# Moving VectorE's two variance aggregations one slot on, behind the next state's scans, in a fused Mamba and mixture-of-experts layer

## The chip, the cores and the metric

One core of one Trainium2 chip runs the whole program. The metric is the device time of one execution in microseconds (us). Engines go by the profile's names: PE is TensorE (PEld its weight loads), DVE is VectorE, ACT is ScalarE, POOL is GpSimd, SP is the queue that issues the plain DMAs. Every engine works through its own list of instructions in order; they meet at semaphores.

## What is computed

The layer takes x of 8 sequences by 1024 tokens by 256 channels, in float32, through a state-space block and a mixture of experts, each behind a layer norm and with a residual:

```python
def _layernorm(x, axis=-1, eps=1e-05):
    m = jnp.mean(x, axis=axis, keepdims=True)
    v = jnp.var(x, axis=axis, keepdims=True)
    return (x - m) / jnp.sqrt(v + eps)
...
            def step(state, inp):
                ut, dtt, bt, ct = inp
                dA = jnp.exp(jnp.clip(dtt[:, :, None] * A, -5.0, 5.0))
                dB = dtt[:, :, None] * bt[:, None, :] * ut[:, :, None]
                state = dA * state + dB + 1e-06
                y = jnp.sum(state * ct[:, None, :], axis=-1) + D * ut
                return (state, y)
...
    x = x + _L0_attn_ref(_layernorm(x, axis=-1), ...)
    x = x + _L0_ffn_ref(_layernorm(x, axis=-1), ...)
```

In front of the scan stand an input projection, a causal convolution over 4 taps that mixes all 512 channels, and the projections to dt, B and C; behind it a gate and an output projection. The second block sends each token to 2 of 8 experts and to one shared expert.

## The kernel before

**Tiling.** The 8192 tokens are cut into 32 chunks of 256, four to a sequence. The scan has 16 states; a chunk is worked off in 16 slots, one state to a slot, and four chunks are in flight at once: in the slots of a chunk's scan (`scan`), the chunk before it gets its output projection, second norm, routing and shared expert (`post`), the chunk after it its convolution and projections (`proj`), and the one after that its first norm (`norm`). Behind the last chunk come 71 tiles of 256 rows of the chosen experts.

**One state in its slot.** POOL forms B times dt·u, five slots ahead (L1094). ACT forms the decay (L848), and copies the product into PSUM banks, half a state at a time, adding 1e-6 (L864). DVE runs four scans of 128x256 (L1309), two to a bank. Then the state is multiplied by C: for even states up to 12 on POOL, one slot later (L1083); for the others on DVE right behind the scans, in two halves (L1318), each followed by a small copy of the last column (L1323) that is left out in a sequence's fourth chunk. PE sums the products over states (L640). There are three PSUM banks for six half states in turn: ACT may fill a bank only when DVE has scanned it and, for a state that DVE multiplies, has multiplied and copied it.

**The two layer norms.** Each needs mean and variance of 256 tokens. DVE makes two statistics passes of 128x256 (L1255), waits on a semaphore until both are written, makes two aggregations of 6 numbers to 2 (L1259, L1260), and raises `p_var_ready` (first norm, of x) or `o_var_ready` (second norm, of x plus the block's output). POOL waits for that and makes four small operations (`rstd`: L1099, L1102, L1105, L1108), which give scale and shift; ACT applies them (L873). In DVE's list the first norm's passes and aggregations stand in slot 2, behind the scans of state 2; the second's in slot 4, behind the scans of state 4 and the residual's addition (L1340), which waits for PE's output projection (L656). In POOL's list the first `rstd` is in slot 3, behind the product of state 2, and the second in slot 5, behind the product of state 4. ACT applies the first in its slot 4 and the second in its slot 6.

**The order of the work** is written out by hand: each engine has a `__call__` that loops over the slots and issues what belongs there.

```python
                step.sync()
                settle()
                for k in range(NT - 1):
                    step.did(vec_e.bn_aggr(mv[:, k, :], st[:, k, :]))
```

`step.sync()` is the wait for the passes (L1256).

When `scan` is empty, behind the last chunk, the slots of the last `post` also carry the first seven expert tiles (`tile`, at the end of slots 2, 4, 5, 7, 9, 10 and 11); there POOL sends a finished tile in slots 6, 7, 8 and on (L1223).

Of the kernel before, what the change touches and what calls it, by code (L numbers as in the profile page):

```python
# [102 lines left out]
def build(nc, x, wx, wconv, wz, wdt, wbc, wout, conv_b, dt_b, d_skip, a_log, wgate, wgu, wd, out):  # L103
# [6 lines left out]
    with ctx:  # L110
# [46 lines left out]
        x_in = [sb(f"x_in{i}", [P, NT, DM]) for i in range(2)]  # L157
# [1074 lines left out]
        def _(dve):  # L1232
# [16 lines left out]
                def sync(self):  # L1249
                    dve.wait_ge(self.sem, self.c.index * self.per + self.k)  # L1250

            def stats(c, src, st, mv, step, ready, done):
                wait(dve, done, c.index * RSTD_STEPS)
                for k in range(NT):
                    step.did(vec_e.bn_stats(st[:, k, :], src[:, k, :]))  # L1255
                step.sync()  # L1256
                settle()
                for k in range(NT - 1):
                    step.did(vec_e.bn_aggr(mv[:, k, :], st[:, k, :]))  # L1259
                vec_e.bn_aggr(mv[:, NT - 1, :], st[:, NT - 1, :]).then_inc(ready, 1)  # L1260

            def norm_stats(c):
                dve.wait_ge(x_loaded[c.par], c.pair * 16 + 16)
                wait(dve, xn_ready, c.index * NT)
                stats(c, x_in[c.par], p_st, p_mv, Steps(norm_step, NORM_STEPS, c), p_var_ready, p_rstd_ready)

            def low_normed(c):
                dve.wait_ge(evac, c.index * EVACS + 1)
# [18 lines left out]
            def scans(c, n, flag):  # L1287

                if n % 2 == 0:
                    with dve.If(flag > 0):  # L1290
                        dve.wait_ge(da_ready, c.index * NS + n + 2)
                        pair = room[:, VRING + n % RING:VRING + n % RING + 2, :, :]
                        vec_e.tensor_scalar_max(pair, pair, CLIP_EXP).then_inc(clip_done, 1)
                        dve.wait_ge(clip_done, c.index * (NS // 2) + n // 2 + 1)
                        settle()
                dve.wait_ge(da_ready, c.index * NS + n + 1)
                by_pool, by_dve = kept(c.plus(-1), n + 1)
                if c.pos and n in BY_POOL:
                    dve.wait_ge(carry_done, by_pool)
                if c.pos and n not in BY_POOL:  # L1300
                    dve.wait_ge(dve_kept, by_dve)
                for h in range(2):
                    dve.wait_ge(v_ready, halves(c, n) + h + 1)
                    for j in range(2):
                        b = 2 * h + j
                        init = carry[:, n, b:b + 1] if c.pos else 0.0
                        p = v_slot(c, n, h)[:, j * TC:(j + 1) * TC]
                        s = v[n % VRING][:, b, :] if n in BY_POOL else p
                        last = vec_e.tensor_tensor_scan(s, da[n % RING][:, b, :], p, init, ALU.mult, ALU.add)  # L1309
                    last.then_inc(half_ready, 1)  # L1310
# [22 lines left out]
            def finish(c, slot, step):  # L1333
                if slot == 0:
                    post_gate(c)
                if slot == 4:
                    dve.wait_ge(o_ready, c.index * POST_USES + 3)
                    dve.wait_ge(res_loaded, c.index * 16 + 16)
                    r = x1[c.par][:, :, :].rearrange("p k d -> p (k d)")
                    step.did(vec_e.tensor_tensor(out=r, in0=o_bank[:, :], in1=r, op=ALU.add))  # L1340
                    step.sync()
                    dve.sem_inc(o_free, 1)
                    stats(c, x1[c.par], o_st, o_mv, step, o_var_ready, o_rstd_ready)
                if slot == 9:
                    dve.wait_ge(o_ready, c.index * POST_USES + 5)
                    settle()
                    lg = o_bank[:, 0:NT * FFNS].rearrange("p (k e) -> p k e", k=NT)
                    for k in range(NT - 1):
                        step.did(vec_e.max(top[:, k, :], lg[:, k, 0:EXPERTS]))
                    vec_e.max(top[:, NT - 1, :], lg[:, NT - 1, 0:EXPERTS]).then_inc(top_ready, 1)  # L1350
                    wait(dve, r_exp_ready, c.index)
                    vec_e.tensor_copy(lg_shared[:, :], lg[:, :, EXPERTS]).then_inc(lg_done, 1)
                    dve.wait_ge(top_ready, c.index + 1)
                    settle()
                    for k in range(NT):
                        step.did(vec_e.max_index(top_i[:, k, :], top[:, k, :], lg[:, k, 0:EXPERTS]))
                    step.sync()
                    full = [P, PICKS, NT, EXPERTS]
                    vec_e.tensor_tensor(
                        out=hot[:, :, :, :],  # L1360
                        in0=o_bank[:, NT * FFNS:NT * FFNS + EXPERTS].unsqueeze(1).unsqueeze(1).to_broadcast(full),
                        in1=top_i[:, :, 0:PICKS].rearrange("p k n -> p n k").unsqueeze(3).to_broadcast(full),
                        op=ALU.is_equal).then_inc(hot_ready, 1)
                    dve.wait_ge(hot_ready, c.index + 1)
                    dve.sem_inc(o_free, 1)
                if slot == 11:
                    dve.wait_ge(r_den_ready, c.index + 1)
                    step.did(vec_e.reciprocal(w_sh[c.par][:, :], r_den[:, 1, :]))
                    vec_e.reciprocal(xn2[c.par][:, :, W_COL], r_den[:, 0, :])
                    dve.wait_ge(o_ready, c.index * POST_USES + 6)  # L1370
                    for n in range(PICKS):
                        last = vec_e.tensor_tensor(
                            out=picked[:, n, :, :],
                            in0=o_bank[:, 0:NT * EXPERTS].rearrange("p (k e) -> p k e", k=NT), in1=hot[:, n, :, :],
                            op=ALU.mult)
                    step.did(last)
                    vec_e.tensor_copy(base[:, :], o_bank[:, NT * EXPERTS:(NT + 1) * EXPERTS]).then_inc(o_free, 1)  # L1377
                    step.sync()
                    vec_e.tensor_reduce(dest_f[:, :], picked[:, :, :, :].rearrange("p n k e -> p (n k) e"), AX.X,
                                        ALU.add).then_inc(dest_f_ready, 1)  # L1380
                    assert step.k == POST_STEPS, step.k
# [101 lines left out]
            class Body(Phases):  # L1483
                eng = dve

                def start(self):
# [5 lines left out]
                    for b in range(KD):  # L1492
# [16 lines left out]
                    vec_e.tensor_scalar_mul(neg_a[:, :, :], a_exp[:, :, :], -0.5).then_inc(dve_const, 1)  # L1509
                    vec_e.reduce_max(a_max[:, 0:1], a_exp[:, :, :].rearrange("p b n -> p (b n)"), AX.X) \  # L1510
                        .then_inc(dve_const, 1)
                    norm_stats(Chunk(0, 0))
                    for n in range(TAPS * KM):
                        if n == TAPS * KM - 1:
                            low_normed(Chunk(0, 0))
# [6 lines left out]
                    dve.wait_ge(comp_done, TAPS * KM + 1)  # L1522
                    vec_e.tensor_tensor(out=w_z[1][:, :, :], in0=raw_z, in1=w_z[0][:, :, :], op=ALU.subtract) \
                        .then_inc(low_done, 1)
                    norm_stats(Chunk(0, 1))
                    dve.wait_ge(a_max_done, 1)
                    vec_e.tensor_scalar(out=a_flag[:, :], in0=a_max[:, 1:2], scalar1=CLIP, scalar2=None,
                                        op0=ALU.is_gt).then_inc(dve_const, 1)
# [12 lines left out]

                def __call__(self, scan, post, proj, norm):
                    step = Steps(post_step, POST_STEPS, post) if post else None
                    for slot in range(NS):
                        if scan:
                            scans(scan, slot, self.flag)
                        if scan and slot not in BY_POOL:
                            c_times_state(scan, slot)
                        if post:
                            finish(post, slot, step)  # L1550
                        if proj and slot in (8, 9):
                            proj_dt(proj, slot - 8)
                        if proj and slot == 11:
                            proj_gate(proj, 0)
                            proj_gate(proj, 1)
                        if norm and slot == 15:
                            low_normed(norm)
                        if norm and slot == 2:
                            norm_stats(norm)
                        if post:  # L1560
                            for u in units_of(slot, GATED_SLOT):
                                gated(post, u)
                            if slot == MIX_SLOT and late_of(post):
                                mix(late_of(post))

                            if scan and scan.index == CHUNKS - 1 and slot == 10:
                                vec_e.tensor_copy(sure_base[:, :], base[:, :]).then_inc(table_step, 1)
                            if scan and scan.index == CHUNKS - 1 and slot == 13:
                                tables.sure()
                        t = tile_at(scan, slot)  # L1570
                        if t:
                            self.tile(t, False)
# [63 lines left out]
```

## Time and profile before

| | |
|---|---|
| median of 3 runs | 2793.7 us (2789.83 to 2795.86) |
| the profiled execution | 2794.09 us, of which the span of instructions is 2792.1 us |
| PE / PEld busy | 2496.7 us (89%) / 2184.1 us (78%) |
| DVE busy | 2226.8 us (80%) |
| ACT busy | 2026.2 us (73%) |
| POOL busy | 2231.8 us (80%) |
| mean granted PE clock | 0.964 of full speed |
| chain that ended last | DVE 37%, PE 37%, ACT 14%, issue 10% |

The scanned chunks fill the span up to about 2180 us, the expert tiles the rest. Busy shares are means over both stages, so they say little of either; a wait that follows an operation in a list is put down to whoever released it last. In the chain of waits a row is a stretch of work with nothing to spare, as far as the profile can tell; in a timeline the idle time of the engine ahead of a row stands in brackets with its releaser.

### The profile page before, as it was taken

The page shows a single profiled execution, that of the slowest core. Times are in us where ns is not written, and L with a number is a line of the kernel's source. Part 1 is how long each engine was busy: PE and PEld are TensorE (multiplying, and loading weights), DVE is VectorE, ACT ScalarE, POOL GpSimd, SP SyncE. Part 2 cuts the span into 40 slices and gives each one's busy share as a digit, 9 for nine tenths or more (in the row PEclk, how much of TensorE's full clock was granted, in tenths as well). Part 3 has the DMA queues.
Part 4 walks back from the last instruction along what each step waited for, and adds up shares of the span by engine and source line. Part 5 has one row for each costly group of instructions (what it writes and reads, how often), then busy time and mean ns, then how long its engine had stood idle before and what let it go on. Part 6 is the DMA issues. An engine that isn't in the chain of part 4 may idle for free.

```text
span 2792.1 us, 48364 instructions
## 1 busy us (share of the span) xinstructions
PE 2496.7 (89%) x15192; PEld 2184.1 (78%) x15192; DVE 2226.8 (80%) x4903; ACT 2026.2 (73%) x4669; POOL 2231.8 (80%) x1352
## 2 busy tenths in 40 slices
PE   7788898888888888888898889888887899999998
PEld 4677887777777777777787778777776788888887
DVE  2899999999999999999999999999999433333332
ACT  2888888888888888888888888888887223333332
POOL 1999999999999999999999999999998233333333
PEclk9899999999999999999999999999997999999999
DMA  5222222222222222222222222222221578888886
GB/s 179 78 77 91 85 81 81 83 85 81 81 93 95 88 84 81 84 94 83 81 88 88 81 81 84 85 80 81 92 95 43 157 198 218 198 203 199 203 199 154
DMA packets 137331, 307.95 MB, mean 110 GB/s; under 512 B 14960, under 2 KB 79088, under 8 KB 136944
## 3 DMA queue, kind: packets, MB, share of 16 engines
q1 hardware_dynamic: 110288, 268.65, 31.1%
q0 software_dynamic: 26784, 36.20, 6.5%
q8 instruction: 120, 1.97, 0.3%
q14 instruction: 139, 1.14, 0.1%
HBM read 257.04 MB, written 47.75 MB: 109 GB/s over the span
## 4 chain that ended last, share of the span: by engine, by line
DVE 37%; PE 37%; ACT 14%; issue 10%; DMA 1%; POOL 1%; DVEq 0%; POOLq 0%; ACTq 0%; SPq 0%
DVE bank L1309 14%; PE bank L698 13%; DVE room L1309 9%; PE bank L706 9%; DVE room L1318 7%; ACT room L848 6%; PE bank L592 5%; ACT bank L864 5%; PE bank L640 2%; PE bank L656 2%; PE bank L570 2%; ACT bank L906 1%; PE bank L773 1%; PE bank L629 1%; PE bank L603 1%
## 5 line engine op out<-in xcount | busy, mean ns | idle before, releaser
L1094 POOL TENSOR_TENSOR room<-dtu,b_all 128x1024 f32<-128x1024 f32 x512 | 1205.2, 2373 | 22.6 <-DVE dtu L1535 13.8
L848 ACT ACTIVATE room<-room,neg_a 128x256 f32<-128x256 f32 x2048 | 868.1, 498 | 0.8 <-DVE room L1275 0.8
L864 ACT ACTIVATE bank<-room,eps_col 128x512 f32<-128x512 f32 x1024 | 695.2, 683 | 237.7 <-DVE carry L1323 162.6
L640 PE MATMUL bank<-ident,room 128*128 128x128 f32 x4096 | 553.8, 283 | 171.4 <-POOL room L1083 86.0
L640 PEld LDWEIGHTS bank<-ident,room 128*128 128x128 f32 x4096 | 481.7, 146 | 227.4 <-POOL room L1083 95.5
L1309 DVE TENSOR_TENSOR_SCAN bank<-room,carry,bank 128x256 f32<-128x256 f32 x864 | 577.5, 733 | 21.5 <-ACT bank L864 20.7
L1083 POOL TENSOR_TENSOR room<-room,c_all 128x1024 f32<-128x1024 f32 x224 | 532.2, 2376 | 46.3 <-issue 26.1
L1223 POOL DMA_INDIRECT out<-room,ids x142 | 220.1, 1550 | 368.4 <-DMA out<-room,ids 205.0
L1309 DVE TENSOR_TENSOR_SCAN room<-room,carry,bank 128x256 f32<-128x256 f32 x672 | 447.8, 724 | 11.0 <-ACT bank L864 10.4
L592 PE MATMUL bank<-xnT,w_conv 128*128 128x256 f32 x3072 | 406.0, 288 | 7.0 <-ACT xnT L887 5.5
L1398 DVE SCALAR_TENSOR_TENSOR room<-room,bank 128x256 f32<-128x256 f32 (+1 forms) x213 | 89.3, 419 | 386.2 <-ACT room L964 386.2
L698 PE MATMUL bank<-room 128*128 128x256 f32 (+1 forms) x1704 | 392.3, 379 | 0.1
L592 PEld LDWEIGHTS bank<-xnT,w_conv 128*128 128x128 f32 x3072 | 381.1, 191 | 11.4 <-ACT xnT L887 5.8
L1318 DVE TENSOR_TENSOR room<-bank,c_all 128x512 f32<-128x512 f32 x576 | 379.1, 675 | 0.0
L698 PEld LDWEIGHTS bank<-room 128*128 128x128 f32 (+1 forms) x1704 | 302.2, 181 | 56.4 <-DVE room L1401 0.5
L964 ACT ACTIVATE room<-bank 128x256 f32<-128x256 f32 (+1 forms) x213 | 81.3, 382 | 249.6 <-PE bank L698 249.6
L698 PE MATMUL bank<-xn2T,w_gu 128*128 128x256 f32 (+1 forms) x768 | 210.6, 423 | 54.9 <-DVE base L1377 54.9
L603 PE MATMUL bank<-uT,w_dt 128*128 128x256 f32 x1024 | 231.6, 379 | 0.0
L698 PEld LDWEIGHTS bank<-xn2T,w_gu 128*128 128x128 f32 (+1 forms) x768 | 148.8, 203 | 91.6 <-DVE base L1377 62.3
L603 PEld LDWEIGHTS bank<-uT,w_dt 128*128 128x128 f32 x1024 | 189.6, 190 | 23.6 <-issue 0.4
L706 PE MATMUL bank<-room 128*128 128x256 f32 (+1 forms) x852 | 196.0, 379 | 1.4 <-issue 1.4
L1309 DVE TENSOR_TENSOR_SCAN bank<-room,bank 128x256 f32<-128x256 f32 x288 | 175.7, 673 | 15.1 <-ACT bank L864 14.7
(170 smaller groups left out, 3006.5 us busy)
## 6 DMA issues: line engine op xcount, KB each, us to landing
b_all<-b_scratch SPq DMA_DIRECT2D x128, 512.0 KB, 4.0
c_all<-b_scratch SPq DMA_DIRECT2D x128, 512.0 KB, 5.2
room<-in_wgu SPq DMA_DIRECT2D x71, 704.0 KB, 5.9
room<-in_wd SPq DMA_DIRECT2D x71, 384.0 KB, 3.6
room<-x_by_expert SPq DMA_DIRECT2D x71, 260.0 KB, 3.0
x_in<-in_x SPq DMA_DIRECT2D x32, 256.0 KB, 5.9
x<-in_x SPq DMA_DIRECT2D x32, 256.0 KB, 2.7
out<-x SPq DMA_DIRECT2D x32, 256.0 KB, 4.3
```

The source lines that it names most:

```text
L592: last = mm(pr_bank[1 - half][:, j * TC:(j + 1) * TC], w_conv[w_part][:, t, b, col:col + P], xnT[x_part][:, b, t:t + TC], start=(n == 0 an ...
L603: last = mm(pr_bank[half][:, j * TC:(j + 1) * TC], w_dt[:, b, col:col + P], uT[c.par][:, b, :], start=(b == 0), stop=(b == KD - 1))
L640: last = mm(tr_bank[k][:, b * P:(b + 1) * P], v[n % VRING][:, b, k * P:(k + 1) * P], ident[:, :], is_transpose=True, start=False, stop=(n ...
L698: last = mm(bank[0:rows, g * TC:(g + 1) * TC], w[:, b, col:col + rows], xT[:, b, :], start=(b == 0), stop=(b == KM - 1))
L706: last = mm(bank[:, k * DM:(k + 1) * DM], h[0:rows, m, k * P:(k + 1) * P], w[0:rows, m, :], start=(m == 0), stop=(m == HB - 1))
L848: last = af(da[n % RING][:, b, :], dt[c.par][:, b, :], ACT.Exp, scale=neg_a[:, b, n:n + 1])
L864: af(v_slot(c, n, h)[:, :], v[n % VRING][:, 2 * h:2 * h + 2, :].rearrange("p b t -> p (b t)"), ACT.Identity, bias=eps_col[:, 0:1]).then_in ...
L1083: nc.gpsimd.tensor_tensor(out=s, in0=s, in1=row, op=ALU.mult).then_inc(pool_product, 1)
L1094: nc.gpsimd.tensor_tensor(out=v[n % VRING][:, :, :], in0=dtu[:, :, :], in1=row, op=ALU.mult) \
L1223: nc.gpsimd.indirect_dma_start(out=out[:, :], out_offset=bass.IndirectOffsetOnAxis(ap=ids[t.pos][:, k:k + 1], axis=0), in_=yt[t.par][:, k, ...
L1309: last = vec_e.tensor_tensor_scan(s, da[n % RING][:, b, :], p, init, ALU.mult, ALU.add)
L1318: vec_e.tensor_tensor(out=v[n % VRING][:, 2 * h:2 * h + 2, :], in0=v_slot(c, n, h)[:, :].rearrange("p (j t) -> p j t", j=2), in1=row, op=A ...
```

## The change

The helper `stats` is cut in two: `stats` makes the passes, the new `aggregate` waits for them, aggregates and raises the semaphore. At the start of the program the two follow each other as before. In the slots, `aggregate` for the first norm is issued in slot 3 and that for the second in slot 5, each behind the four scans of that slot and ahead of the product with C. The passes stay in slots 2 and 4. POOL's, ACT's, PE's and SP's lists stay as they are.

```diff
-            def stats(c, src, st, mv, step, ready, done):
+            def stats(c, src, st, step, done):
                 wait(dve, done, c.index * RSTD_STEPS)
                 for k in range(NT):
                     step.did(vec_e.bn_stats(st[:, k, :], src[:, k, :]))
+
+            def aggregate(st, mv, step, ready):
                 step.sync()
                 settle()
                 for k in range(NT - 1):
                     step.did(vec_e.bn_aggr(mv[:, k, :], st[:, k, :]))
                 vec_e.bn_aggr(mv[:, NT - 1, :], st[:, NT - 1, :]).then_inc(ready, 1)
...
                     for slot in range(NS):
                         if scan:
                             scans(scan, slot, self.flag)
+                        if norm and slot == 3:
+                            aggregate(p_st, p_mv, norm_steps, p_var_ready)
+                        if post and slot == 5:
+                            aggregate(o_st, o_mv, step, o_var_ready)
                         if scan and slot not in BY_POOL:
                             c_times_state(scan, slot)
```

DVE's list in a chunk with all four parts, slots 4 and 5, before (the scans appear as SCALAR_TENSOR_TENSOR; `o_st` are the second norm's passes, `o_mv` its mean and variance, `x_1` the residual):

```order
L1340 TENSOR_TENSOR x_1<-bank,x_1 128x512
L1255 BN_STATS o_st<-x_1 128x6 x2
L1259 BN_AGGR o_mv<-o_st 128x2
L1260 BN_AGGR o_mv<-o_st 128x2
L1309 SCALAR_TENSOR_TENSOR bank<-room,carry,bank 128x256 x4
L1318 TENSOR_TENSOR room<-bank,c_all 128x512
L1323 COPY carry<-bank 128x2
```

and now:

```order
L1342 TENSOR_TENSOR x_1<-bank,x_1 128x512
L1255 BN_STATS o_st<-x_1 128x6 x2
L1311 SCALAR_TENSOR_TENSOR bank<-room,carry,bank 128x256 x4
L1261 BN_AGGR o_mv<-o_st 128x2
L1262 BN_AGGR o_mv<-o_st 128x2
L1320 TENSOR_TENSOR room<-bank,c_all 128x512
L1325 COPY carry<-bank 128x2
```

The four scans of state 5 have moved between the passes and the aggregations; slots 2 and 3 have the same picture with `p_st`, `p_mv` and the scans of state 3.

In the last `post` there are no scans. DVE's list there, slots 4 and 5, before (L1398 and L1401 are an expert tile's gate, L1585 and L1586 its row numbers and weights):

```order
L1340 TENSOR_TENSOR x_1<-bank,x_1 128x512
L1255 BN_STATS o_st<-x_1 128x6 x2
L1259 BN_AGGR o_mv<-o_st 128x2
L1260 BN_AGGR o_mv<-o_st 128x2
L1398 SCALAR_TENSOR_TENSOR room<-room,bank 128x256
L1401 TENSOR_TENSOR room<-room,bank 128x256
```

and now:

```order
L1255 BN_STATS o_st<-x_1 128x6 x2
L1400 SCALAR_TENSOR_TENSOR room<-room,bank 128x256
L1403 TENSOR_TENSOR room<-room,bank 128x256
...
L1400 SCALAR_TENSOR_TENSOR room<-room,bank 96x256
L1403 TENSOR_TENSOR room<-room,bank 96x256
L1261 BN_AGGR o_mv<-o_st 128x2
L1262 BN_AGGR o_mv<-o_st 128x2
```

There the aggregations have moved behind the whole of the second expert tile's work on DVE.

## Rows read from the trace of the kernel before

**Rows 1.** Busy time by engine, 330 to 2050 us: busy, (instructions), clock, DMA share, GB/s.

```profile
330.00:2050.00 1720.00, 1520.63 (x10036) 1354.61 (x10035) 1646.16 (x3493) 1495.15 (x3452) 1638.70 (x966) 0.97 0.26 85
```

**Rows 2.** Chain that ended last: start us, us, what; places of the statistics.

```profile
141.94 0.66 DVE p_st L1255 x2
...
1069.52 3.46 PE bank L656 x16
...
1139.28 0.70 DVE x L1340
...
1986.58 0.66 DVE p_st L1255 x2
```

**Rows 3.** Timeline of DVE: start us, us, instruction, [idle before]; slots 4, 5, 9.

```profile
1006.15 0.76 DVE L1255 BATCH_NORM_STATS2 o_st<-x 128x6 f32<-128x256 f32 x2
1007.05 0.18 DVE L1259 BATCH_NORM_AGGREGATE o_mv<-o_st 128x2 f32<-128x6 f32 x1
1007.15 0.15 DVE L1260 BATCH_NORM_AGGREGATE o_mv<-o_st 128x2 f32<-128x6 f32 x1
1007.21 2.67 DVE L1309 TENSOR_TENSOR_SCAN bank<-room,carry,bank 128x256 f32<-128x256 f32 x4
1009.79 0.68 DVE L1318 TENSOR_TENSOR room<-bank,c_all 128x512 f32<-128x512 f32 x1
...
1025.90 0.15 DVE L1323 COPY carry<-bank 128x2 f32<-128x2 f32 x1
1025.96 0.16 DVE L1349 MAX8 top<-bank 128x8 f32<-128x8 f32 x1
```

**Rows 4.** Timeline of ACT, same chunk, slot 5.

```profile
1010.62 0.69 ACT L864 ACTIVATE bank<-room,eps_col 128x512 f32<-128x512 f32 x1 [1.44 <-DVE carry L1323]
1011.25 0.82 ACT L897 ACTIVATE uT<-bank,vec 128x256 f32<-128x256 f32 x2
```

**Rows 5.** Timeline of PE, same chunk: the last part of the convolution.

```profile
1006.91 3.12 PE L592 MATMUL bank<-xnT,w_conv 128*128 128x256 f32 x24
```

**Rows 6.** Timeline of POOL, same chunk: the second norm's first step.

```profile
1010.35 0.21 POOL L1099 TENSOR_TENSOR o_var<-o_mv,ln_eps 128x2 f32<-128x2 f32 x1
```

**Rows 7.** Timeline of DVE in the next chunk, a fourth one, slots 3 to 5.

```profile
1067.77 1.27 DVE L1318 TENSOR_TENSOR room<-bank,c_all 128x512 f32<-128x512 f32 x2
...
1073.01 0.69 DVE L1340 TENSOR_TENSOR x<-bank,x 128x512 f32<-128x512 f32 x1 [1.41 <-PE bank L656]
...
1077.48 0.67 DVE L1318 TENSOR_TENSOR room<-bank,c_all 128x512 f32<-128x512 f32 x1
```

**Rows 8.** Timeline of POOL in that fourth chunk.

```profile
1066.98 0.18 POOL L1099 TENSOR_TENSOR p_var<-p_mv,ln_eps 128x2 f32<-128x2 f32 x1
...
1075.81 0.19 POOL L1099 TENSOR_TENSOR o_var<-o_mv,ln_eps 128x2 f32<-128x2 f32 x1
...
1080.52 2.36 POOL L1094 TENSOR_TENSOR room<-dtu,b_all 128x1024 f32<-128x1024 f32 x1 [0.85 <-PE bank L640]
```

**Rows 9.** Timeline of PE: the same 12 matmuls at two chunks' starts.

```profile
987.03 2.83 PE L706 MATMUL bank<-w_dn,hid 128*128 128x256 f32 x12 [0.39 <-issue]
...
1053.48 5.46 PE L706 MATMUL bank<-w_dn,hid 128*128 128x256 f32 x12 [0.39 <-issue]
```

**Rows 10.** Granted clock there: PE, PEld, DVE, ACT, POOL busy; PEclk; DMA.

```profile
1053.00:1059.00 6.00, 5.61 (x15) 4.47 (x15) 6.00 (x11) 4.65 (x11) 6.00 (x3) 0.50 0.71 200
987.00:990.00 3.00, 2.97 (x15) 2.67 (x16) 3.00 (x5) 2.20 (x6) 3.00 (x2) 1.00 1.01 249
```

**Rows 11.** Timeline of DVE in the last `post`: end of the second tile.

```profile
2197.65 0.42 DVE L1401 TENSOR_TENSOR room<-room,bank 96x256 f32<-96x256 f32 x1
```

**Rows 12.** Timeline of POOL there: the first sends.

```profile
2196.80 1.66 POOL L1223 DMA_INDIRECT out<-room,ids  x1 [4.64 <-issue]
...
2204.93 1.53 POOL L1223 DMA_INDIRECT out<-room,ids  x1 [4.60 <-ACT room L1054]
```

**Rows 13.** Timeline of ACT there: the second norm is applied.

```profile
2205.28 1.08 ACT L873 ACTIVATE xn<-x,o_shift,o_rstd 128x256 f32<-128x256 f32 x2
```

More of the change, by code:

```diff
@@ L1260, in stats, with norm_stats @@
                 vec_e.bn_aggr(mv[:, NT - 1, :], st[:, NT - 1, :]).then_inc(ready, 1)
-            def norm_stats(c):
+            def norm_stats(c, step):
                 dve.wait_ge(x_loaded[c.par], c.pair * 16 + 16)
                 wait(dve, xn_ready, c.index * NT)
-                stats(c, x_in[c.par], p_st, p_mv, Steps(norm_step, NORM_STEPS, c), p_var_ready, p_rstd_ready)
+                stats(c, x_in[c.par], p_st, step, p_rstd_ready)
             def low_normed(c):
@@ L1342, in finish @@
                     dve.sem_inc(o_free, 1)
-                    stats(c, x1[c.par], o_st, o_mv, step, o_var_ready, o_rstd_ready)
+                    stats(c, x1[c.par], o_st, step, o_rstd_ready)
                 if slot == 9:
@@ L1511, in start @@
                         .then_inc(dve_const, 1)
-                    norm_stats(Chunk(0, 0))
+                    steps_0 = Steps(norm_step, NORM_STEPS, Chunk(0, 0))
+                    norm_stats(Chunk(0, 0), steps_0)
+                    aggregate(p_st, p_mv, steps_0, p_var_ready)
                     for n in range(TAPS * KM):
@@ L1524, in start @@
                         .then_inc(low_done, 1)
-                    norm_stats(Chunk(0, 1))
+                    steps_1 = Steps(norm_step, NORM_STEPS, Chunk(0, 1))
+                    norm_stats(Chunk(0, 1), steps_1)
+                    aggregate(p_st, p_mv, steps_1, p_var_ready)
                     dve.wait_ge(a_max_done, 1)
@@ L1543, in __call__ @@
                     step = Steps(post_step, POST_STEPS, post) if post else None
+                    norm_steps = Steps(norm_step, NORM_STEPS, norm) if norm else None
                     for slot in range(NS):
@@ L1558, in __call__ @@
                         if norm and slot == 2:
-                            norm_stats(norm)
+                            norm_stats(norm, norm_steps)
                         if post:
```

## The prediction

> **What bounds the kernel now.** I read busy time by stage first, because the shares of the whole span mix two stages. While chunks are scanned, DVE is busy 1646.16 of 1720 us and POOL 1638.70 [rows 1]: 96% and 95%, so either could set the pace. The chain of waits says which does where. DVE's statistics passes of the first norm stand on it 14 times, the first at 141.94 us and the last at 1986.58 [rows 2], in the second and third chunks of most sequences. In the fourth chunks the chain runs through PE there, and the output projection is followed by PE's own next work; in the first chunks of six sequences PE's output projection is followed on the chain by DVE's residual addition [rows 2]. So the change touches the path in about half of the chunks, and a timeline has to tell what it is worth in each kind.
>
> **What the change does on DVE.** In the third chunk whose rows stand above, the passes of the second norm end at 1006.15 + 0.76 = 1006.91 and the next scan starts at 1007.21, 0.30 later; between them lie a pause and two tiny aggregations [rows 3]. Elsewhere DVE starts an instruction before the one ahead of it is through: the product with C starts at 1009.79, while the scans' row ends at 1007.21 + 2.67 = 1009.88, so 0.09 before that end [rows 3]. Without the wait and the aggregations the scan would thus start at about 1006.83, 0.38 earlier. The aggregations come back behind the scans at their pitch: the second starts 0.10 behind the first, the scan 0.06 behind the second [rows 3], so 0.16. Their semaphore is long satisfied by then. That a satisfied wait costs nothing is seen in slot 9: the maximum there waits for PE, has a bookkeeping increment like that of the aggregations in front of it, and starts 0.06 behind the start of the copy ahead of it [rows 3]. So the scans of states 3 and 5 start 0.38 earlier and everything behind the aggregations 0.38 - 0.16 = **0.22 us earlier, 0.44 for both norms** of a chunk.
>
> Here a page of the Trainium skill speaks against the change: "VectorE: DVE Perf Modes", section "The DRAIN you can't avoid", has the engine empty its pipe after every operation and finds that a semaphore adds nothing. By it the pause would go along with the aggregations, and the sum would be 0. The two gaps above say otherwise for this kernel; the case stands among the rivals.
>
> **Where the 0.44 us arrives.** In that same chunk ACT waits 1.44 us for DVE's copy of state 5 before it may fill the next bank, and then goes on to the convolution's result at 1011.25 [rows 4]. That result left PE at 1006.91 + 3.12 = 1010.03 [rows 5], so ACT can come 1.2 us sooner before PE holds it. The whole 0.44 passes, and behind it ACT and DVE have the chain. In the 14 chunks with this picture: 14 x 0.44 = 6.2 us. In the fourth chunks DVE waits 1.41 us for PE's output projection at the residual [rows 7]: what is saved in slot 2 is lost in that wait, and the chain bypasses what is saved in slot 4. In the first chunks I also take nothing, since PE stands ahead of the residual there too [rows 2]; the six additions of 0.22 on the chain are the upper side. Bounds: 0 if all of it is lost, and 31 chunks x 0.44 = 13.6 us if all of it passes. I take 6.2, the count of the chain.
>
> **What the change does to POOL.** It asks for the variance at fixed places in its own list, and now gets it some 2.4 us later. In the third chunk it asks at 1010.35 [rows 6]; the new aggregations would end at 1009.79 - 0.38 + 0.10 + 0.15 = 1009.66, in time by 0.7. In a fourth chunk, where DVE and ACT keep no carry and POOL is ahead, they are late: the first norm's would end at 1067.77 - 0.38 + 0.25 = 1067.64 [rows 7] against POOL's 1066.98 [rows 8], a wait of 0.66; the second's at 1077.48 - 0.13 = 1077.35 against 1075.81, up to 1.54 in all and not on top of the other, since a POOL that is late asks later. Over the eight fourth chunks that is at most 8 x 1.54 = 12.3 us of new POOL waits, at least none where POOL happens to be later; I take half, some 6 us. What hides them: a little later in the same chunk POOL already waits 0.85 for PE [rows 8], and PE, not POOL, has the chain in that chunk [rows 2]. So I cost them at nothing; without the cover, all of it counts.
>
> **The end of the scans.** In the last chunk's `post` the aggregations move behind the second tile, which DVE finishes at 2197.65 + 0.42 = 2198.07 [rows 11]. POOL's four norm steps then hold its first send, which began at 2196.80, until about 2200, as they stand ahead of it in POOL's list. The next send began at 2204.93 after 4.60 us of idling [rows 12], and ACT applies the norm only at 2205.28 [rows 13]. Both are covered: 0, at worst the 3 us of the send's delay once.
>
> **Sum.** 2794.1 us, the profiled execution's own time (its span of 2792.1 and 2.0 around it), less 6.2: 2787.9. That execution lay 0.4 above the median of the runs, so against the median of 2793.7 I forecast **2787.5 us**, 0.22% faster. A difference under 0.2%, 5.6 us, can hardly be told from none here, and the border of 2788.1 lies inside this case.
>
> **Rivals.**
> - *The gain goes nowhere: 2793.7.* Two ways: the pause belongs to the pair of operations wherever it stands (the page's rule above), or POOL, with 1638.70 of 1720 us busy [rows 1], sets the pace once DVE is shorter. For the second: POOL is as full as DVE. Against it: its idle time is 81 us over some 26 chunks, 3 us in each, and the change asks for 0.44.
> - *POOL pays: slower.* In the fourth chunks POOL waits for the variance behind scans that used to follow it. If that delay is not taken back by its later waits for PE, POOL's products arrive late for the rest of the chunk and the next. Price: 6 us, up to 12.3, on top of a lost gain: 2800, up to 2806. It decides where POOL's idle time behind slot 5 of a fourth chunk is under the 1.54 us it loses; the 0.85 seen soon behind [rows 8] covers half, the rest must come from further waits.
> - *PE's clock falls less often: faster by more.* At 1053 us PE runs at a granted clock of 0.50, the 1.2 GHz level, and 12 matmuls take 5.46 us; at 987 the same 12 take 2.83 at 1.00, the 2.4 GHz level [rows 9, 10]. Where the chunk begins slowly, DVE later waits up to 1.41 us for PE [rows 7], and the fourth and first chunks mostly do begin so. A shift of a few tenths of a microsecond may change which starts are slow; nothing in the trace says which way. If half of some 14 slow starts became fast ones: 7 x 1.4 = 10 us more, 2777. The opposite, slow starts in chunks that now begin fast, would cost less, as there PE has over a microsecond to spare [rows 4, 5].
>
> **How the numbers follow.** The forecast gets 0.50, no gain 0.22, POOL pays 0.10, the clock's help 0.18. The forecast's own range is 2784 to 2791, with about two thirds of it below 2788.1. Faster: 0.18 + 0.33 = 0.51; slower: 0.10; same: 0.17 + 0.22 = 0.39. The range of 2777 to 2797 reaches from the clock's gain to past the runs that no gain would give, and leaves out most of the case in which POOL pays.
>
> **What would show it.** In the timeline of DVE the scan of state 3 starts just before the passes' row ends, the two aggregations behind the scans lie 0.10 apart with no pause ahead of them, and ACT's wait for the copy of state 5 falls from 1.44 to about 1.0. POOL's first norm step waits for DVE only in fourth chunks, by 0.3 to 1.6 us, and its waits for PE behind shrink by as much. Wrong would be: a pause of 0.2 us or more between the scans and the aggregations (the pair carries it); POOL waiting in every chunk; or the period of a second and third chunk unchanged with the waits gone, which would mean that another engine holds them.

## The result: 2775.8 us against 2794.7, and the profile after

The changed kernel takes 2775.78 us (median of 5 runs, 2771.45 to 2781.76), the kernel before 2794.68 beside it (2789.83 to 2798.57). The ratio is 0.9932 with an interval of 0.9913 to 0.9951: 19 us faster, three times the forecast gain of 6.2, and 1.2 us below the range that was given.

The profiled execution took 2776.36 us, its span 2774.6. From the page of the changed kernel, busy time and the chain by engine:

```profile
PE 2487.3 (90%) x15192; PEld 2172.3 (78%) x15192; DVE 2221.9 (80%) x4903; ACT 2025.6 (73%) x4669; POOL 2231.1 (80%) x1352
DVE 38%; PE 30%; ACT 15%; issue 11%; DMA 1%; POOL 1%; DVEq 0%; POOLq 0%; ACTq 0%; SPq 0%
```

DVE is busy only 5 us less, and PE's share of the chain has fallen from 37% to 30%. In the stage of [rows 1] the engines are fuller than before:

```profile
330.00:2050.00 1720.00, 1533.75 (x10169) 1364.00 (x10168) 1657.15 (x3527) 1510.06 (x3487) 1654.62 (x976) 0.97 0.26 86
```

More instructions fit into the same 1720 us. All of the gain lies between the first and the last output gate (L1329 on DVE before, L1331 now), 31 chunks apart: 2039.65 us before, 2020.73 now. A gate stands in slot 0 of the next chunk, so here it also marks that chunk's start. The first gate is 0.4 us later, and what follows the last gate takes 1.1 us longer.

**On DVE the pause is gone.** Timeline of DVE in a second chunk, slots 4 and 5, to be held against [rows 3]:

```profile
931.58 0.75 DVE L1255 BATCH_NORM_STATS2 o_st<-x 128x6 f32<-128x256 f32 x2
932.25 2.65 DVE L1311 TENSOR_TENSOR_SCAN bank<-room,carry,bank 128x256 f32<-128x256 f32 x4
934.81 0.16 DVE L1261 BATCH_NORM_AGGREGATE o_mv<-o_st 128x2 f32<-128x6 f32 x1
934.88 0.15 DVE L1262 BATCH_NORM_AGGREGATE o_mv<-o_st 128x2 f32<-128x6 f32 x1
934.95 0.66 DVE L1320 TENSOR_TENSOR room<-bank,c_all 128x512 f32<-128x512 f32 x1
```

The scan starts 0.08 before the passes' row ends, and the aggregations take 0.07 each between starts. Counted from the chunk's output gate, the product with C of state 3 starts at 11.76 us instead of 12.03, that of state 5 at 19.81 instead of 20.36: 0.27 for each norm and **0.55 for both**, where 0.44 was forecast. ACT takes it over; its wait of 1.44 [rows 4] is 1.16 now (about 1.0 was forecast, but ACT itself already comes earlier by the first norm's 0.27):

```profile
935.77 0.69 ACT L864 ACTIVATE bank<-room,eps_col 128x512 f32<-128x512 f32 x1 [1.16 <-DVE carry L1325]
936.40 0.82 ACT L897 ACTIVATE uT<-bank,vec 128x256 f32<-128x256 f32 x2
```

and the work behind it starts at once.

**POOL waits in fourth chunks, as expected.** Timelines of POOL and of DVE in the fourth chunk whose like is in [rows 7, 8]:

```profile
1058.89 0.19 POOL L1099 TENSOR_TENSOR p_var<-p_mv,ln_eps 128x2 f32<-128x2 f32 x1 [0.64 <-DVE p_mv L1262]
...
1067.42 0.19 POOL L1099 TENSOR_TENSOR o_var<-o_mv,ln_eps 128x2 f32<-128x2 f32 x1
```

```profile
1062.82 0.69 DVE L1342 TENSOR_TENSOR x<-bank,x 128x512 f32<-128x512 f32 x1 [0.27 <-PE bank L656]
```

The wait of 0.64 for the first norm was worked out as 0.66; for the second norm POOL waits in this chunk not at all. Over the eight fourth chunks POOL waits 4.1 us for the two variances, against the 6 that were taken. Its waits ahead of its large products shrink there from 16.6 to 7.9. But DVE's wait for PE at the residual has fallen from 1.41 to 0.27, which was not expected: over all chunks, by the view of that line, from 10.7 us in 10 waits to 6.0 in 8.

**How long the four kinds of chunks take**, from output gate to output gate, mean in us:

| chunk of a sequence | before | changed |
|---|---|---|
| second (8) | 66.29 | 65.64 |
| third (8) | 66.17 | 65.80 |
| fourth (8) | 65.76 | 64.95 |
| first (7) | 64.84 | 64.22 |

The fourth and first chunks, in which I had counted nothing, gain most: 10.8 of the 18.9 us. The fourth chunks one by one, with PE's mean granted clock from 3 us before the chunk's start to 6 behind it, the time to the next gate, and DVE's wait for PE at the residual:

| sequence | 1 | 2 | 3 | 4 | 5 | 6 | 7 | 8 |
|---|---|---|---|---|---|---|---|---|
| before: clock | 1.00 | 0.62 | 0.81 | 0.62 | 0.81 | 0.81 | 0.81 | 0.75 |
| before: us | 64.84 | 67.03 | 65.61 | 67.09 | 66.05 | 65.76 | 65.46 | 64.26 |
| before: wait | 0 | 1.37 | 0 | 1.41 | 0 | 0 | 0 | 1.69 |
| changed: clock | 1.00 | 1.00 | 0.81 | 0.81 | 1.00 | 0.81 | 1.00 | 0.99 |
| changed: us | 64.27 | 64.28 | 65.78 | 65.69 | 64.66 | 66.00 | 64.35 | 64.59 |
| changed: wait | 0 | 0 | 0.30 | 0.27 | 0 | 0.28 | 0 | 0.42 |

The eighth is the last chunk of all, in which nothing is projected or normed for a next one. Of the others, the chunk that begins at full clock in both kernels gains 0.57, the two that stay at 0.81 gain nothing, the one that goes from 0.62 to 0.81 gains 1.4, and the three whose start has become fast gain 1.1 to 2.8.

**PE's clock at the chunk's start.** In the nine microseconds from 3 before a gate to 6 behind it the mean granted clock of PE was 0.887 before and is 0.945 now; it is under 0.9 at 16 of the 31 starts before, and at 10 now (a slow start below is one of these). In the eleven microseconds ahead of that it went the other way, from 0.886 to 0.861. In both kernels the clock falls in one of the two stretches at every start: where it holds in the earlier one (a mean of 0.95 or more: 11 starts before, 6 now), the start behind is slow each time; where it falls there, 15 of 20 starts are fast before and 21 of 25 now. The same fourth chunk in both kernels, busy time by engine in the two stretches; the number behind POOL's (x...) is PE's clock. Before:

```profile
1833.90:1844.90 11.00, 5.64 (x40) 4.72 (x40) 10.93 (x26) 8.34 (x19) 10.05 (x8) 1.00 0.10 36
1844.90:1853.90 9.00, 8.69 (x52) 7.70 (x50) 8.97 (x17) 6.27 (x14) 8.98 (x5) 0.81 0.50 133
```

Changed:

```profile
1817.80:1828.80 11.00, 7.13 (x40) 5.88 (x40) 10.93 (x26) 8.36 (x19) 10.03 (x8) 0.84 0.10 37
1828.80:1837.80 9.00, 8.61 (x63) 8.10 (x62) 8.96 (x17) 6.26 (x14) 8.97 (x5) 1.00 0.47 132
```

PE does the same 40 matmuls in the first stretch of both, with idling for the products of the states 12 (POOL) and 15 (DVE). Before, the clock held there and fell in the second stretch, where PE is full; now it falls in the first, where PE is idle a third of the time anyway, and PE gets 63 matmuls done in the second instead of 52. The pause for state 12 is as long as before (2.68 and 2.67 us); the one for state 15 lasts 3.58 us before and 2.24 now, because PE at the lower level comes later to it: the same 8 matmuls between the pauses (L698) take 1.89 us before and 3.27 now.

### The profile page after: what moved, and what is told of

Same layout as the page of the kernel before. It is cut to its first block, busy times and chain, and to the rows that moved or that the text cites. A ratio compares the mean times of both kernels' runs of the same rounds, so it can differ in the third digit from the quotient of the medians.

```text
span 2774.6 us, 48364 instructions
## 1 busy us (share of the span) xinstructions
PE 2487.3 (90%) x15192; PEld 2172.3 (78%) x15192; DVE 2221.9 (80%) x4903; ACT 2025.6 (73%) x4669; POOL 2231.1 (80%) x1352
## 4 chain that ended last, share of the span: by engine, by line
DVE 38%; PE 30%; ACT 15%; issue 11%; DMA 1%; POOL 1%; DVEq 0%; POOLq 0%; ACTq 0%; SPq 0%
DVE bank L1311 14%; PE bank L698 12%; DVE room L1311 10%; PE bank L706 8%; DVE room L1320 7%; ACT room L848 6%; ACT bank L864 5%; PE bank L592 4%; PE bank L640 2%; PE bank L656 2%; PE bank L570 2%; ACT bank L906 1%; DMA out<-room,ids 1%; DVE hid L1390 1%; DVE zs L1286 1%
## 5 line engine op out<-in xcount | busy, mean ns | idle before, releaser
L640 PE MATMUL bank<-ident,room 128*128 128x128 f32 x4096 | 545.6, 280 | 171.3 <-POOL room L1083 98.5
L640 PEld LDWEIGHTS bank<-ident,room 128*128 128x128 f32 x4096 | 475.8, 144 | 227.6 <-POOL room L1083 108.0
L592 PE MATMUL bank<-xnT,w_conv 128*128 128x256 f32 x3072 | 404.3, 288 | 7.0 <-ACT xnT L887 5.5
L698 PE MATMUL bank<-room 128*128 128x256 f32 (+1 forms) x1704 | 392.4, 379 | 0.0
L592 PEld LDWEIGHTS bank<-xnT,w_conv 128*128 128x128 f32 x3072 | 379.5, 190 | 11.2 <-ACT xnT L887 5.7
L698 PEld LDWEIGHTS bank<-room 128*128 128x128 f32 (+1 forms) x1704 | 302.2, 181 | 56.3 <-issue 0.4
L698 PE MATMUL bank<-xn2T,w_gu 128*128 128x256 f32 (+1 forms) x768 | 222.8, 443 | 51.8 <-DVE base L1379 51.8
L698 PEld LDWEIGHTS bank<-xn2T,w_gu 128*128 128x128 f32 (+1 forms) x768 | 154.4, 210 | 92.8 <-DVE base L1379 59.3
```

The lines of the kernel that those rows point to most:

```text
L592: last = mm(pr_bank[1 - half][:, j * TC:(j + 1) * TC], w_conv[w_part][:, t, b, col:col + P], xnT[x_part][:, b, t:t + TC], start=(n == 0 an ...
L640: last = mm(tr_bank[k][:, b * P:(b + 1) * P], v[n % VRING][:, b, k * P:(k + 1) * P], ident[:, :], is_transpose=True, start=False, stop=(n ...
L698: last = mm(bank[0:rows, g * TC:(g + 1) * TC], w[:, b, col:col + rows], xT[:, b, :], start=(b == 0), stop=(b == KM - 1))
```

## The experiments

Three theories went into them. A: DVE's saving reaches the path in second and third chunks, some 8 us, and the clock's falling less often at chunk starts gives some 11. B: the saving passes in all 31 chunks, 17 us, and the clock only goes along. C: it is POOL's later variance, the order, that helps, and not the pause.

**One norm at a time.** The aggregations of the other norm go back to their slot.

```diff
-                        if post and slot == 5:
-                            aggregate(o_st, o_mv, step, o_var_ready)
...
                     stats(c, x1[c.par], o_st, step, o_rstd_ready)
+                    aggregate(o_st, o_mv, step, o_var_ready)
```

First norm only:

> Only the first norm's aggregations move to slot 3; the second norm's stand in slot 4 as before. Theory A (DVE's saving in second and third chunks, some 8 us for both norms, and PE's clock falling less often at chunk starts, some 11 us): 0.27 us per chunk on DVE, 2784 to 2791, slow chunk starts between 9 and 17. Theory B (the saving passes in all 31 chunks, the clock only goes along): 31 x 0.27 = 8 us, 2786. Theory C (it is the later variance on POOL, not the pause, that helps): no statement on the size, but the two halves need not add up.

Measured 2787.9 us, ratio 0.9969 (0.9958 to 0.998): 8 us faster. Clock under 0.9 at 15 starts. Second norm only, with the same edit on the other call:

> Only the second norm's aggregations move to slot 5. Theory A: 2784 to 2791, as for the first norm alone; with the first norm's run the gains add up to 19 us only roughly, because the clock's part goes in steps. Theory B: 2786, and the two gains add up. Theory C: no statement on the size.

Measured 2790.5, ratio 0.9981 (0.9972 to 0.999): 5.4 us, clock under 0.9 at 17 starts. The halves give 13.4 of the 19 us. Neither lowers the count of slow starts much; both together do. These two runs do not decide between A and B: the first norm's 8 us are what B gives, the second norm's 5.4 (2.8 to 7.8) are less than that, and both lie in A's range.

**The pause put back in the new place.** Behind the aggregations DVE waits for them.

```diff
                         if norm and slot == 3:
                             aggregate(p_st, p_mv, norm_steps, p_var_ready)
+                            dve.wait_ge(p_var_ready, norm.index + 1)
+                            settle()
                         if post and slot == 5:
                             aggregate(o_st, o_mv, step, o_var_ready)
+                            dve.wait_ge(o_var_ready, post.index + 1)
+                            settle()
```

> Both aggregations moved as in the change, and behind each DVE waits until they are written, so that a pause like the old one stands in slots 3 and 5. DVE loses its saving, POOL gets the variance as late as in the change or a little later. Theories A and B: the gain is gone, 2789 to 2799, and product with C of state 5 back at 20.3 us or later from the chunk's start. Theory C: the gain stays, 2772 to 2782.

Measured 2796.67 beside 2795.88, ratio 1.0009 (1.0 to 1.0018): the gain is gone, and theory C with it. Slow starts are 16 again, as before. DVE's timeline of this kernel shows what a wait for one's own last instruction costs:

```profile
1009.48 0.15 DVE L1262 BATCH_NORM_AGGREGATE o_mv<-o_st 128x2 f32<-128x6 f32 x1
1009.85 0.69 DVE L1320 TENSOR_TENSOR room<-bank,c_all 128x512 f32<-128x512 f32 x1 [0.22 <-DVE o_mv L1262]
```

From start to start 0.37 us pass here, and 0.07 in the changed kernel, between the same two instructions.

**The pause twice in the old place.** The kernel before, where DVE also waits for the aggregations.

```diff
                 vec_e.bn_aggr(mv[:, NT - 1, :], st[:, NT - 1, :]).then_inc(ready, 1)
+                dve.wait_ge(ready, c.index + 1)
+                settle()
```

> The kernel before, with a second pause: DVE also waits until the aggregations are written, in slots 2 and 4. Theory A: second and third chunks longer by some 0.5 us each, about 8 us, the clock's part as it is or a little worse, 2798 to 2808. Theory B: 31 chunks, 2810 to 2815.

Measured 2807.5, ratio 1.0037 (1.0023 to 1.005), 11.9 us slower. Second chunks take 67.10 and third ones 66.70, so 0.81 and 0.53 more; fourth ones, at 65.51, take no more than before, first ones, at 65.40, take 0.56 more. Slow starts are 19. The total lies in A's range of 2798 to 2808 and under B's, but its interval, 2802 to 2809.5, ends just short of B's 2810.

**Zeros on PE where it idles.** Eight matmuls of zeros, which add zero to the sums over states, stand ahead of PE's waits for the products of states 12 and 15.

```diff
+                if n in (12, 15):
+                    for k in range(NT):
+                        for b in range(KD):
+                            mm(tr_bank[k][:, b * P:(b + 1) * P], zeros[:, 0, 0:P], ident[:, :], start=False, stop=False,
+                               skip_group_check=True)
                 if n in BY_POOL:
                     pe.wait_ge(pool_product, by_pool)
```

In the kernel before:

> The kernel before, with 8 matmuls of zeros on PE ahead of its waits for the products of states 12 and 15, where it idles; they add zero to the sums. Theory A: the clock falls less often at chunk starts, 2778 to 2788. Theory B: 2790 or more, since the clock was not what held the chunks.

Measured 2782.39, ratio 0.9952 (0.9938 to 0.9966): 13.5 us from the clock alone, with DVE's, ACT's and POOL's lists untouched. The clock is under 0.9 at 5 starts instead of 16. Second and third chunks stay at 66.18 and 66.16; fourth ones go to 65.14 and first ones to 63.66. Chunk by chunk, the 15 that begin at full clock in both kernels take the same time (0.0 us in sum), and the 11 whose start has become fast take 12.0 us less. The five slow starts that are left are all of fourth chunks. This is the clearest verdict against B, which gave 2790 or more. In the changed kernel:

> The changed kernel with the same 8 matmuls of zeros ahead of PE's waits for the products of states 12 and 15. Theory A: no slow chunk starts in either kernel, so what is left between this and the kernel before with the zeros (2782.4) is DVE's saving alone: 0.55 in second and third chunks and in fourth ones that no longer wait for PE, nothing in first ones (63.66 in both): 8 to 13 us, 2769 to 2775. Theory B: 17 us, 2764 to 2767, first chunks too.

Measured 2766.43, ratio 0.9894 (0.9879 to 0.9909). No start is slow. The means are now 65.62, 65.63, 64.61 and 63.67 us: against the kernel before with zeros, second chunks gain 0.56, third 0.53, fourth 0.53 and first nothing. The fourth chunks' mean is no clean figure: four of the slow starts that were left give 1.2 to 1.4 each, and the last chunk of all, which also began slowly there, takes 2.8 more. The three fourth chunks that begin at full clock in both gain 0.56, 0.53 and 0.57. So at full clock DVE's saving passes whole in second, third and, as far as these three tell, fourth chunks: 8.7 us measured in the 16 second and third ones, and an estimate of 7 x 0.55 = 3.9 in the fourth ones but the last, 12.6 in all. The two medians lie 16.0 apart, each with an interval of 4 us to either side. Theory A had the fourth chunks half wrong, B the first ones.

**More zeros**, 16 in place of 8 in both places, which only doubles a loop's count:

> The changed kernel with 16 matmuls of zeros in each of the two places in place of 8. If the clock still falls somewhere with 8, this is faster than with 8, 2764 to 2772; if 8 are enough, the same; if PE's time is short at the chunk's start, slower than with 8 by up to 1 us per second chunk, where PE waits only 0.65 us ahead of the chunk's start.

Measured 2766.67, the same: 8 are enough, and 16 still fit into PE's idle time.

**The halves again, with zeros.**

> Zeros on PE as in the kernel before with them (2782.4), and only the first norm's aggregations moved. If without slow starts DVE's saving simply passes in all but the first chunks, it is 24 x 0.27 = 6.5 us: 2774 to 2778. If the two moves help only together, as the sum of the halves without zeros (13.4 of 19 us) could mean, 2780 or more.

> The same with only the second norm's aggregations moved: 2774 to 2778 if the saving simply passes and the halves add up; 2780 or more if they help only together.

Measured 2775.0 (ratio 0.9935, 0.9922 to 0.9949) and 2775.94 (0.9938, 0.9924 to 0.9951): 7.4 and 6.5 us below the 2782.4 of the kernel before with zeros, 13.9 in sum, against 16.0 for both moves. With the clock mostly out of the way (four slow starts in each) the two moves add up within the intervals.

**Zeros in one place only**, both in the changed kernel; `if n in (12, 15)` becomes `if n == 12` or `if n == 15`.

> The changed kernel with the 8 zeros only ahead of the wait for state 12's product, the earlier pause. If the pause at the chunk's start is what costs, the clock still falls there, 2770 to 2777; if the two pauses count together, as fast as with both places, 2766.

> The changed kernel with the 8 zeros only ahead of the wait for state 15's product, right before the chunk's start. If a fall of the clock in the earlier pause is harmless, as its place suggests, this is as fast as both places, 2765 to 2768; if not, 2770 or more.

Ahead of state 12 only: 2799.95, ratio 1.0023 (1.0013 to 1.0032), slower than the kernel before. Ahead of state 15 only: 2766.95, ratio 0.9905 (0.9889 to 0.992), as fast as both. The first was a surprise in its size. The same two stretches of the same fourth chunk as above, with zeros at state 12:

```profile
1835.20:1846.20 11.00, 6.41 (x43) 5.31 (x42) 10.93 (x26) 8.36 (x19) 10.02 (x8) 0.90 0.10 36
1846.20:1855.20 9.00, 9.00 (x50) 8.18 (x49) 8.97 (x17) 5.69 (x13) 8.98 (x5) 0.75 0.48 134
```

and at state 15:

```profile
1811.10:1822.10 11.00, 8.91 (x56) 7.70 (x56) 10.93 (x26) 8.35 (x19) 10.04 (x8) 0.84 0.10 36
1822.10:1831.10 9.00, 8.62 (x64) 8.10 (x62) 8.96 (x17) 6.28 (x14) 8.98 (x5) 1.00 0.50 135
```

With the zeros in the earlier pause the clock is under 0.9 at all 31 starts, and in the stretch ahead of them at 3. PE's timeline there shows the pause for state 15 and the same 12 matmuls as in [rows 9], for the most part at the lower level (a granted clock of 0.60 over their row):

```profile
1845.31 1.97 PE L645 MATMUL bank<-ident,room 128*128 128x128 f32 x8 [3.58 <-DVE room L1325]
1847.07 4.57 PE L711 MATMUL bank<-w_dn,hid 128*128 128x256 f32 x12
```

With the zeros in the later pause, the clock is back at 1.00 by the time they run, and the chunk starts at full clock (the profile shows each matmul of zeros as two):

```profile
1818.83 1.95 PE L637 MATMUL bank<-ident,zeros 128*128 128x128 f32 x16
1821.23 1.09 PE L645 MATMUL bank<-ident,room 128*128 128x128 f32 x8 [0.45 <-DVE room L1325]
1822.70 2.83 PE L711 MATMUL bank<-w_dn,hid 128*128 128x256 f32 x12 [0.38 <-issue]
```

These two kernels have one list on every engine but for the place of eight matmuls, and lie 33.0 us apart over 31 starts: about 1.1 us for a slow start. By that the 10 slow starts of the changed kernel cost 10.6 us, and it is 8.8 to 9.4 above the versions with none. Chunk by chunk against the version with zeros in both places, the ten that begin slowly take 9.4 us more in sum; of the other 21 all but the last chunk take the same to 0.03 us.

## Why the prediction was wrong

- **DVE's saving: the mechanism was right, the size somewhat low.** The pause goes, a satisfied wait costs nothing, and ACT takes the time over. The term was 0.44 us a chunk and measured 0.55. The Trainium skill ("VectorE: DVE Perf Modes", section "The DRAIN you can't avoid"), weighed against it, has the engine empty its pipe after every operation and finds that a semaphore costs nothing extra. The traces do not agree with it for a wait on the operation just issued: 0.07 us pass without the wait and 0.37 with it, between the same two instructions.
- **Where it arrives: the step that failed.** "In the fourth chunks DVE waits 1.41 us for PE's output projection at the residual [rows 7]: what is saved in slot 2 is lost in that wait". I read this wait in one fourth chunk and took it for all eight, and for fixed. In the kernel before it stands in three of them, which begin at a clock of 0.62 to 0.75 (table above). One of the 14 rows that I counted on the chain as those of second and third chunks is that of a fourth chunk, the one that begins at full clock:

```profile
274.49 0.66 DVE p_st L1255 x2
```

  What decides is how the chunk begins. At full clock a fourth chunk gains 0.53 to 0.57 like the second and third ones. Where it stays at 0.81 it gains nothing, as the forecast has it: DVE's wait at the residual goes from 0 to 0.3, and ACT's wait for the convolution's result (L592), which the forecast looked at in a third chunk alone, from 0.55 and 0.62 to 0.94. With the change five of the eight begin at full clock, before it one did. With zeros on PE in both places the saving is some 12.6 us in place of 6.2.
- **The first chunks: the number was right, the reason was not.** They gain nothing, as forecast: 63.66 us with either list at full clock. But PE's output projection does not hold them then; DVE has no wait at the residual in any of the seven. ACT's wait for the convolution takes up what is saved. The same first chunk in the kernel before and in the changed one, both with zeros in both places:

```profile
352.89 0.84 ACT L902 ACTIVATE uT<-bank,vec 128x256 f32<-128x256 f32 x2 [0.27 <-PE bank L592]
```

```profile
350.27 0.84 ACT L902 ACTIVATE uT<-bank,vec 128x256 f32<-128x256 f32 x2 [0.79 <-PE bank L592]
```

  Both are 20.90 us behind the chunk's start. The reason given held only in the first chunks that began slowly, six of seven before. At full clock the number came out by luck.
- **The clock: right as a rival, wrong as an alternative.** It was set beside the forecast with a chance of 0.18, at up to 10 us. It came on top of the saving instead, and opened the fourth chunks to it. In the two profiled executions the ten chunks whose start has become fast give 11.9 of the 18.9 us, saving included; the eleven that begin at full clock in both give 4.9, and the other ten 2.1. Six slow starts fewer are worth about 6 us at 1.1 us each, or 4 by the two pairs of medians (zeros are worth 13.5 us in the kernel before and 9.4 in the changed one). A whole saving of some 13 and a clock worth 4 to 6 make up the 19 within their intervals; the split is no sharper than that, as the slow fourth chunks pass no saving.
- **POOL pays: wrong, as thought.** The waits came where and about as large as worked out, 4.1 us against 6, and POOL's later waits became shorter by more.
- **The gain goes nowhere: wrong**, both ways. POOL's waits ahead of its large products in second chunks fell from 3.8 to 0.3 us, summed over all eight: there it has almost none left to give.
- **The end of the scans: nothing seen, as forecast.** POOL sends the first two expert tiles 4.0 and 4.7 us later behind the last gate than before, the first of them behind the norm's steps as worked out (the last step starts at 2181.33, the send at 2182.21). By the fourth tile, sent 51.1 us behind the gate against 50.9, the delay is gone. The 1.1 us by which this stretch is longer lie within what varies there: the four versions of the changed kernel with zeros have the same lists behind the last gate and take 616.9 to 620.2 us, the kernel before 618.2.

What stays open is why the shorter chunk makes the clock fall in the earlier stretch more often and at chunk starts less. That the place of the fall is worth the time is shown; that the change moved it is seen in the profiles of one execution each, 16 and 10 slow starts, and each half of the change alone leaves 15 and 17.

## What to carry to other kernels

A wait for its own last instruction cost DVE a pause of 0.3 us here; where nobody needs the result at once, put the dependent instruction behind other work of that engine, after checking when its reader asks. When a lane of the profile "waits for PE" right behind a pause of PE, look at PE's granted clock there before you call the wait a bound, and count in how many chunks it stands before you multiply. A few matmuls of zeros ahead of the last pause before a full stretch were worth 8.8 us here on top of the change: with them this kernel runs in 2767 us, 1% below the kernel before. Ahead of the earlier pause the same zeros make it 24 us slower than with none.

## What was not expected of the hardware

- Matmuls of zeros hold the clock up: with 8 of them ahead of both pauses of the changed kernel the clock was 1.00 at all 31 starts; in the kernel before, 26 of 31 starts were fast instead of 15.
- With PE kept busy in the earlier pause alone the clock fell in the next one at every start, and the kernel was slower than with no zeros at all (2800 against 2776 us).
- The mean clock over the span says little: 0.980 with zeros ahead of state 15 only and 0.989 with zeros in both places, at 2767 and 2768 us in the profiled executions. What counted was where it fell.
